# A vision-transformer layer with spiking attention and a mixture of experts on one core: attention sums closed on TensorE, the second normalisation computed from an unscaled product, expert-weight work in another order

## The chip, the core and the metric

One core of a Trainium2 chip. A core has five instruction streams that run side by side and meet at semaphores: TensorE (PE, matrix products into PSUM), VectorE (DVE), ScalarE (ACT), GpSimd (POOL) and SyncE (SP), which here issues most DMA transfers. The metric is the device time of one execution in microseconds; smaller is better.

## What is computed

The reference is one layer of a vision transformer on 16 images: a patch embedding, spiking attention with a residual, and a mixture of experts with a residual. Cut to what matters:

```python
def spike(x):
    return floor(clip(x, 0.0, 4.0) + 0.5)

# patches: x beside four shifted copies, 16x16 patches -> 36 tokens of 128
y = conv(xs, conv_w) + conv_b
y = layernorm(y, eps=1e-3) * gamma + beta
h = y @ dense_w + dense_b
h = concatenate([cls_tok, h])            # 37 tokens per image, 592 in all

# attention: 8 heads of 16
x = layernorm(h, eps=1e-5)
qkv = spike(x) @ Wqkv.T                  # normalised over all tokens
q, k, v = (spike(part) for part in batchnorm(qkv))
attn = spike(einsum('bhnd,bhmd->bhnm', q, k))
out = spike(einsum('bhnm,bhmd->bhnd', attn, v) * hd ** -0.5)
h = h + out @ Wproj.T + bproj

# 8 experts, 128 -> 512 -> 128, the best two per token
x = layernorm(h, eps=1e-6)
gates, idx = softmax over the two largest of x @ router_w
for e in range(8):
    t = relu(x @ w1[e] + b1[e]) @ w2[e] + b2[e]
    y = layernorm(x + t, gamma[e], beta[e])
    out = out + w[e] * y
h = h + out
```

## The kernel before

Activations stand transposed: 128 features on the partitions, 592 tokens along the row, in two halves of 296 (one PSUM bank each); expert results are turned back into five tiles of up to 128 tokens. The five streams are written out by hand, each as a list of instructions with waits on counted semaphores, so what stands first on an engine runs first, and an engine that waits holds up all that stands behind it.

In order: the patch embedding as matmuls; three normalisations, each as column sums of squares by matmul (`squares`, L578), an inverse root by five small DVE instructions and one of ACT (`factor`, L1108 to L1113), a diagonal matrix of the result (L1116) and a matmul that spreads it over the features (`spread`, L588); between the first two of them the dense product (L599), scaled on DVE (L1127, L1132). Then `xs`, the QKV product (L619), its statistics over tokens (L1157), q, k and v as small whole numbers, scores (L629), their clipping into `A` (L1252 to L1259), the product with v (L675), which leaves even and odd heads in separate columns that DVE adds with two masks (L1266, L1273) before it clips and rounds them (L1277, L1280), the projection (L685) and the residual (L1287, L1290).

The expert stage is bound by fp32 weights that are cut in two fp32r parts, high and low, for exact products. For every expert e the weights w1 have their first row subtracted (POOL `first_row_off`, L441, which needs `head`, the first rows of a pair of experts copied to all partitions by a 512 KB DMA of SP, `pair_head`, L333), the high part is rounded by ACT (`high_first`, L846) and the low one is the remainder (`low_first`, L445 on POOL, L1090 on DVE). SP then lays the bias over the first row (`bias_rows`, L340), and the expert's first product waits for it (`s_row`). For w2, ACT takes row means (`means`, L839), `centre_second` subtracts them (L425 on POOL, L1095 on DVE), and `high_second` (L850) and `low_second` (L431, L1101) cut it. Two heads (experts 4 and 6 with their neighbours) go out only after four `first_row_off`, since they take the place of the first two.

PE runs `first(e, f)` (L721) and `second(e, f)` (L742) for four pieces f of each expert, the next expert's first products ahead of this one's last second products, and at the end of each expert `turn_back` (L753). ACT and DVE make the ReLU in two parts (`high`, L968; `low`, L1328), DVE closes the sum (`close_sum`, L1348), computes each token's factor (`finish`, L1355 to L1364) and weighs it (`weigh`, L1380), and POOL adds it up (`add`, L436). The gates W (to L1390) are computed by DVE while the first expert runs; `gate_ok` tells POOL. ACT copies the transposed gates `wT` (L1015) for a later matmul that adds the betas. At the end DVE makes the last two experts' terms, POOL adds one of them (L499), and DVE closes `acc` (L1424). `stay_awake` (L508) are matmuls without use that fill PE's waits.

## Time and profile before

| | us |
|---|---|
| median of 3 runs | 142.26 (142.11 to 142.68) |
| the profiled execution | 142.04 |
| its span, first to last instruction | 140.2 |
| PE busy in the span | 123.5 (88%) |
| DVE busy | 100.9 (72%) |
| ACT busy | 80.3 (57%) |
| POOL busy | 64.3 (46%) |

The profiled execution has 1.84 us outside its span, and its mean granted TensorE clock is 0.988 of full speed. All starts below count from the start of the span. Busy shares are means over very different stages, and PE's holds the matmuls of `stay_awake` too; which engine is waited for is read from each stage.

### The profile page before, as it was taken

The numbers are of one execution on the slowest core, as the hardware profiler recorded it, in microseconds if no ns is written. First come the engines' busy times: TensorE is split into PE (matmuls) and PEld (weight loads), VectorE is DVE, ScalarE is ACT, GpSimd is POOL, SyncE is SP. The second block draws the span as 40 slices with busy tenths as digits, with TensorE's granted clock in tenths as the row PEclk, the third lists the DMA queues.
The fourth block names the chain that finished last, engine by engine and source line by source line (L and its number), as shares of the span: only waits on it lengthen the run. The fifth ranks groups of instructions, "written<-read, shape, count | busy, mean of one in ns | idle before, by whom it ended". The sixth has DMA issues, their size and how long they took to land.

```text
span 140.2 us, 2892 instructions
## 1 busy us (share of the span) xinstructions
PE 123.5 (88%) x1009; PEld 111.2 (79%) x1009; DVE 100.9 (72%) x281; ACT 80.3 (57%) x262; POOL 64.3 (46%) x68
## 2 busy tenths in 40 slices
PE   4999998999899988777999969998899999999900
PEld 4999785679879967666989959997898999989800
DVE  5057793237699998988984634968789696967983
ACT  0434354078794859788636566676474858384500
POOL 8957503105212038204447893098492816063540
PEclk9999999999999999999999999999999999999995
DMA  5999926999991001700000000000000000000003
GB/s 133 250 302 251 276 75 205 143 350 299 277 323 61 0 5 49 224 36 0 0 5 0 2 4 1 5 2 0 1 0 1 5 0 0 0 0 5 2 0 89
DMA packets 10685, 11.85 MB, mean 85 GB/s; under 512 B 1239, under 2 KB 8286, under 8 KB 10478
## 3 DMA queue, kind: packets, MB, share of 16 engines
q1 hardware_dynamic: 9922, 11.18, 29.2%
q10 hardware_dynamic: 396, 0.36, 1.1%
q0 software_dynamic: 352, 0.12, 0.4%
...
## 4 chain that ended last, share of the span: by engine, by line
PE 64%; DVE 23%; ACT 8%; issue 3%; DVEq 0%; POOL 0%; ACTq 0%
PE PS L721 17%; PE PS L742 17%; PE PS L508 11%; PE PS L560 6%; PE PS L753 3%; PE PS L588 3%; DVE hs L1328 2%; PE PS L578 2%; ACT XT L819 2%; PE PS L599 2%; DVE f_s L1358 1%; DVE f_s L1360 1%; ACT hs L968 1%; PE PS L525 1%; DVE bnst L1157 1%
## 5 line engine op out<-in xcount | busy, mean ns | idle before, releaser
L721 PE MATMUL PS<-X3p,parts 128*128 128x296 f32 x192 | 31.8, 307 | 2.5 <-DVE hs L1328 1.4
L1328 DVE SCALAR_TENSOR_TENSOR hs<-PS,hs 128x592 fp32r<-128x592 f32 x32 | 24.7, 772 | 12.6 <-ACT hs L968 12.5
L968 ACT ACTIVATE hs<-PS 128x592 fp32r<-128x592 f32 x32 | 21.3, 666 | 21.6 <-PE PS L742 18.9
L742 PE MATMUL PS<-hs,parts 128*128 128x296 f32 x192 | 31.9, 303 | 0.1
L721 PEld LDWEIGHTS PS<-X3p,parts 128*128 128x128 f32 x192 | 27.2, 188 | 5.0 <-DVE hs L1328 3.2
L742 PEld LDWEIGHTS PS<-hs,parts 128*128 128x128 f32 x192 | 27.5, 189 | 0.7 <-issue 0.5
L508 PE MATMUL PS<-cst 128*128 128x128 f32 x164 | 20.5, 278 | 0.4 <-DVE A L1252 0.4
L508 PEld LDWEIGHTS PS<-cst 128*128 128x128 f32 x164 | 19.1, 192 | 0.8 <-DVE A L1252 0.5
L436 POOL TENSOR_TENSOR acc<-acc,sq 128x640 f32<-128x640 f32 x6 | 9.3, 1558 | 19.4 <-DVE sq L1380 19.4
L441 POOL TENSOR_TENSOR raw<-raw,head 128x512 f32<-128x512 f32 x8 | 10.2, 1276 | 14.3 <-DVE kvs L1214 8.5
L431 POOL TENSOR_TENSOR parts<-cen,parts 128x512 fp32r<-128x512 f32 x7 | 9.0, 1291 | 8.8 <-PE PS L588 7.4
L973 ACT ACTIVATE junk<-PS 128x128 bf16<-128x128 f32 x35 | 9.2, 286 | 2.0 <-PE PS L753 2.0
L560 PE MATMUL PS<-XT,wkc 128*128 128x512 f32 (+3 forms) x32 | 9.5, 436 | 0.4 <-ACT XT L819 0.4
L508 PE MATMUL PS<-twos 128*128 128x128 f32 x48 | 8.1, 351 | 1.8 <-DVE twos L1044 1.8
L839 ACT ACTIVATE spare<-raw 128x128 bf16<-128x128 f32 x32 | 9.4, 296 | 0.2
L508 PEld LDWEIGHTS PS<-twos 128*128 128x128 f32 x48 | 7.9, 264 | 1.8 <-DVE twos L1044 1.8
L1348 DVE SCALAR_TENSOR_TENSOR ysum<-PS,vecC,X 128x296 f32<-128x296 f32 x16 | 7.6, 519 | 2.3 <-PE PS L742 2.3
L560 PEld LDWEIGHTS PS<-XT,wkc 128*128 128x128 f32 (+1 forms) x32 | 5.2, 190 | 4.6 <-issue 4.5
L1380 DVE SCALAR_TENSOR_TENSOR sq<-PS,frw,gbc 128x128 f32<-128x128 f32 x30 | 8.3, 343 | 0.0
L445 POOL TENSOR_TENSOR parts<-raw,parts 128x512 fp32r<-128x512 f32 x6 | 7.6, 1280 | 0.6 <-ACT parts L846 0.6
L973 ACT ACTIVATION_READ_ACCUMULATOR junk<-PS 128x1 f32 x35 | 7.7, 219 | 0.0
L425 POOL TENSOR_TENSOR cen<-raw,w2m 128x512 f32<-128x512 f32 x6 | 6.3, 1043 | 2.3 <-DVE W L1390 2.3
...
## 6 DMA issues: line engine op xcount, KB each, us to landing
raw<-in_L_ffn_w_dram SPq DMA_DIRECT2D x8, 512.0 KB, 8.7
head<-in_L_ffn_w_dram SPq DMA_DIRECT2D x4, 512.0 KB, 7.1
...
gbc<-in_L_ffn_gamma_dram SPq DMA_DIRECT2D x1, 512.0 KB
...
```

The source lines that it names most:

```text
L431: nc.gpsimd.tensor_tensor(parts[:, e, 3, :], cen[:, e % 2, :], parts[:, e, 2, :].bitcast(F32), ALU.subtract).then_inc(w2_low, 1)
L436: nc.gpsimd.tensor_tensor(acc[:, :, :], acc[:, :, :], last_g, ALU.add).then_inc(acc_ok, 1)
L441: nc.gpsimd.tensor_tensor(raw[:, 0, e, :], raw[:, 0, e, :], head[:, e % 4, :], ALU.subtract).then_inc(w1_sub, 1)
L508: nc.tensor.matmul(PS[:, bank, BANK - 128:BANK], w, w, start=True, stop=True)
L560: mm = nc.tensor.matmul(PS[:, 6 + n, 0:b - a], wkc[0:rows, k, :], XT[0:rows, k, a:b], start=(at == 0), stop=(at == 7))
L721: mm = nc.tensor.matmul(PS[:, first_bank(e, f) + n, 0:TOK // 2], w[i], X3p[:, j, HALVES[n]], start=(i + j == 0), stop=(j == 1))
L742: mm = nc.tensor.matmul(PS[:, 4 + n, 0:TOK // 2], w[i], hs[:, j, f, HALVES[n]], start=(f + i + j == 0), stop=(f == FT - 1 and j == 1))
L839: m = nc.scalar.activation(spare[:, f, :], raw[:, 1, e, 128 * f:128 * f + 128], ACT.Identity, scale=1.0 / D, accum_out=w2m[:, e, f:f + 1])
L968: nc.scalar.activation(in_halves(hs[:, 0, f, :]), halves(first_bank(e, f)), ACT.Relu).then_inc(hi_ok, 1)
L973: nc.scalar.activation(junk[:, t, :], tile5(bank, t), ACT.Square, accum_out=ssq[:, t:t + 1]).then_inc(ssq_ok, 1)
L1328: nc.vector.scalar_tensor_tensor(in_halves(hs[:, 1, f, :]), halves(first_bank(e, f)), 0.0, in_halves(hs[:, 0, f, :]).bitcast(F32), ALU.max ...
L1380: y = nc.vector.scalar_tensor_tensor(to[:, t, :], tile5(bank, t), frw[:, t:t + 1], gbc[:, e, :], ALU.mult, ALU.mult)
```

## The change

It touches every stage behind the convolution.

1. *Second normalisation.* The dense product is made once without the diagonal scaling of the first normalisation; its squares are summed by matmul before that scale is spread, and DVE combines sums, scale and bias in small instructions (`kv`, `kk`, `n_q` to `n_m`). The cls column and the layout by image stand in the tensors from the start, so h1 is one product in place. The remainders of Wqkv (`qkv_rest`) and of Wproj (`proj_rest`) are made on DVE, by POOL before.
2. *Attention.* k's last part and q's odd heads are rounded on ACT; the late scores are copied by ACT (`late_s`) and clipped by DVE in one instruction; v stands with zeros for the heads of the other parity and scaled, so that even and odd heads add up in PSUM (64 matmuls a round, twice as many of half the width), and DVE clips and rounds each round in two instructions.
3. *Expert weights.* POOL has a fixed list in place of a loop; `low_first` of experts 0 and 1 goes to POOL and `low_second(1)` to DVE; row means come in pieces between other work of ACT; the copy `wT` moves ahead on ACT; `add(1)`, `add(2)` and the weight work of experts 6 and 7 wait for the factor of an expert (`ffac`). SP sends the head of experts 4 and 5 after two `first_row_off`, the rows of experts 0 and 1, and, after four, the head of 6 and 7 and the rows from expert 2 on.
4. *End.* `turn_back(6)` stands before `second(7, 0)`; expert 6's last factor stands before `close_sum(7)`; POOL's last two additions (L499) become one of DVE, 128 x 640.

```diff
-            sp.wait_ge(w1_sub, 4)
-            pair_head(4)
-            pair_head(6)
             sp.wait_ge(b1_high, 1)
             sp.wait_ge(b1_low, 1)
-            bias_rows(0, 4)
-            for e in range(4, E):
+            sp.wait_ge(w1_sub, 2)
+            pair_head(4)
+            bias_rows(0, 2)
+            sp.wait_ge(w1_sub, 4)
+            pair_head(6)
+            for e in range(2, E):
...
-            remainder(0)
             first_row_off(0)
+            first_row_off(1)
+            pool.wait_ge(diag_ok, 6)
+            low_first(0)
             pool.wait_ge(qkv_ps, 1)
-            first_row_off(1)
-            pool.wait_ge(spike_ok, 7)
+            low_first(1)
+            pool.wait_ge(os_ok, 2)
+            low_second(0)
+            pool.wait_ge(bc_ps, 3)
             first_row_off(2)
-            first_row_off(3)
-            pool.wait_ge(av_ps, 1)
-            low_first(2)
-            low_first(3)
-
-            pool.wait_ge(bc_ps, 3)
-            low_second(1)
             for half in range(2):
                 pool.wait_ge(x3_part, half + 1)
                 nc.gpsimd.memset(X3p[0:1, 1, HALVES[half]].bitcast(F32), 0.0).then_inc(x3_low, 1)
@@ -466,10 +476,39 @@
             nc.gpsimd.tensor_tensor(gs[:, 3, :], cst[:, C_E:C_E + 1].to_broadcast([128, TILES]), gs[:, 2, :],
                                     ALU.pow).then_inc(gexp, 1)
             pool.wait_ge(gate_ok, 1)
+            low_first(2)
             pool.wait_ge(w2_low, 2)
             centre_second(2)
+            first_row_off(3)
+            low_second(2)
+            low_first(3)
+            centre_second(3)
             first_row_off(4)
+            first_row_off(5)
+            low_second(3)
+            low_first(4)
+            low_first(5)
+            centre_second(4)
+            first_row_off(6)
+            low_second(4)
             pool.wait_ge(acc_ok, 2)
+            add(0)
+            centre_second(5)
+            first_row_off(7)
+            pool.wait_ge(ffac, 2)
+            low_first(6)
+            low_second(5)
+            add(1)
+            centre_second(6)
+            pool.wait_ge(ffac, 3)
+            low_first(7)
+            low_second(6)
+            add(2)
+            centre_second(7)
+            pool.wait_ge(ffac, 4)
+            low_second(7)
+            add(3)
+            add(4)
 
             def inverse_root(e):
...
-            pool.wait_ge(acc_ok, E)
-            for tiles in (slice(0, 3), slice(3, TILES)):
-                nc.gpsimd.tensor_tensor(acc[:, tiles, :], acc[:, tiles, :], diag[:, tiles, :], ALU.add).then_inc(acc_ok, 1)
...
+            pe.wait_ge(dense_ok, 2)
+            pe.wait_ge(y_ok, 1)
+            dense(1, 0)
+            pe.wait_ge(c0_ok, 1)
...
+            pe.wait_ge(u_sb, 2)
+            for t in range(TILES):
+                mm = nc.tensor.matmul(PS[:, 7, t:t + 1], h0[:, 1, 128 * t:128 * t + 128], c0[:, 1:2], start=True, stop=True)
+            mm.then_inc(b_ps, 1)
+            for t in range(TILES):
+                if t in (0, 2):
+                    pe.wait_ge(sq_ok, 3 + t // 2)
+                mm = nc.tensor.matmul(PS[:, 6, t:t + 1], ysum[:, 128 * t:128 * t + 128], ones[:, :], start=True, stop=True)
+            mm.then_inc(var_ps, 1)
...
-
-            squares(2, 6)
-            stay_awake(5, 7)
-            spread(2, 4)
-            stay_awake(6, 7)
-
+            pe.wait_ge(wt_sb, 1)
+            dense(0, 0)
+            spread(2, 2)
+            dense(0, 1)
+            stay_awake(3, 7)
...
-                        for hp in range(4):
-                            mm = nc.tensor.matmul(
-                                PS[32 * hp:32 * hp + 32, 2 * rnd + half, 2 * NT * p:2 * NT * p + 2 * NT],
-                                vtok[rows, pr, 32 * hp:32 * hp + 32], A[rows, hp, pr, :], start=True, stop=True)
+                        for odd in range(2):
+                            for hp in range(4):
+                                at = PAIRS * D * odd + D * pr + 32 * hp
+                                mm = nc.tensor.matmul(PS[32 * hp:32 * hp + 32, 2 * rnd + half, NT * p:NT * p + NT],
+                                                      vtok[rows, at:at + 32], A[rows, hp, pr, NT * odd:NT * odd + NT],
+                                                      start=(odd == 0), stop=(odd == 1))
                 mm.then_inc(av_ps, 1)
...
+                if e + 1 == E:
+                    pe.wait_ge(lo_ok, E * FT - 1)
+                    turn_back(E - 2, 0)
                 second(e, 0)
                 if e == 1:
                     pe.wait_ge(gate_ok, 1)
@@ -769,9 +814,6 @@
                     for t in range(TILES):
                         mm = nc.tensor.transpose(tile5(6, t, E), W8[:, t, :], ident)
                     mm.then_inc(wT_ps, 1)
-                if e + 1 == E:
-                    pe.wait_ge(lo_ok, E * FT - 1)
-                    turn_back(E - 2, 0)
...
+                elif e == 3:
+                    means(7, (0,))
+                elif e == 4:
+                    means(7, (2,))
                 if e + 1 < E:
                     high(e + 1, 0)
+                    if e == 1:
+                        act.wait_ge(wT_ps, 1)
+                        nc.scalar.copy(wT[:, :], wide(6, PAD)[0:E, :]).then_inc(wT_sb, 1)
                     if 0 < e < E - 2:
...
+            qkv_rest(0)
+            inverse(1, 5)
+            r1 = r_of(1)[5]
+            own.mark(nc.vector.scalar_tensor_tensor(n_q[:, :], r1[:, :], 4.0 / D, r1[:, :], ALU.mult, ALU.mult))
+            dve.wait_ge(k_ps, 1)
+            own.then(nc.vector.tensor_scalar(kv[:, 0:2], PS[:, 1, 0:2], 0.5 / D, EPS[1], ALU.mult, ALU.add))
+            own.then(nc.vector.tensor_tensor(kv[:, 2:3], kv[:, 1:2], kv[:, 0:1], ALU.subtract))
+            own.mark(nc.vector.tensor_scalar(kk[:, :], cst[:, C_CLS:C_CLS + TILES], kv[:, 2:3], kv[:, 0:1], ALU.mult, ALU.add))
+            diagonals(1)
+            dve.wait_ge(b_ps, 1)
+            own.then(nc.vector.scalar_tensor_tensor(n_t[:, :], PS[:, 7, 0:TILES], 4.0 / D, r1[:, :], ALU.mult, ALU.mult))
...
+            dve.wait_ge(v_ok, 2)
+            inverse(2)
+            diagonals(2)
             for half in range(2):
-                bands = slice(half * B * SIDE // 2, (half + 1) * B * SIDE // 2)
...
-            nc.vector.tensor_tensor(wrem[:, 1, :, :], wrem[:, 0, :, :], wpart[:, 1, :, :], ALU.subtract).then_inc(wrem_ok, 1)
+            qkv_rest(1)
...
-            low_first(0)
+            dve.wait_ge(s1_ok, 1)
+            dve.wait_ge(t_sb, 2)
+            dve.wait_ge(h_ok, 4)
+            nc.vector.tensor_tensor(h1[:, :], X3[:, 0:TOK], h0[:, 0, 0:TOK], ALU.mult).then_inc(h0_ok, 1)
...
-            low_first(1)
...
             for rnd in range(2):
-                o = [PS[:, 2 * rnd + half, 0:8 * NT].rearrange("p (r e n) -> p r e n", e=2, n=NT) for half in range(2)]
                 dve.wait_ge(av_ps, rnd + 1)
-                own.mark(nc.vector.tensor_scalar(av0[:, 2 * rnd + 1, :, :], o[1][:, :, 0, :], evens[:, 0:1], TIE,
-                                                 ALU.mult, ALU.add))
-                for half in (1, 0):
-                    if half:
-                        own.wait()
-                    else:
-                        dve.wait_ge(av_even, rnd + 1)
-                    own.mark(nc.vector.scalar_tensor_tensor(av[:, 8 * rnd + half:8 * rnd + 8:2, :], o[half][:, :, 1, :],
-                                                            evens[:, 1:2], av0[:, 2 * rnd + half, :, :], ALU.mult, ALU.add))
-            for half in range(2):
-                dve.wait_ge(dve_own, own.n - (1 if half else 2))
-                own.mark(nc.vector.tensor_scalar(av2[:, HALVES[half]], spk[:, HALVES[half]], CAP, RNE, ALU.min, ALU.add))
-            for half in range(2):
-                dve.wait_ge(dve_own, own.n - 1 + half)
-                nc.vector.tensor_scalar(os_[:, HALVES[half]], av2[:, HALVES[half]], RNE, None, ALU.subtract).then_inc(os_ok, 1)
-
-            centre_second(0)
-            centre_second(1)
+                own.then(nc.vector.tensor_scalar(spk[:, HALVES[rnd]].rearrange("p (r h n) -> p h r n", h=2, n=NT),
+                                                 PS[:, 2 * rnd:2 * rnd + 2, 0:4 * NT].rearrange("p h (r n) -> p h r n", n=NT),
+                                                 TIE, CAP, ALU.add, ALU.min))
+                nc.vector.tensor_scalar(os_[:, HALVES[rnd]], spk[:, HALVES[rnd]], RNE, RNE, ALU.add,
+                                        ALU.subtract).then_inc(os_ok, 1)
+
...
+            centre_second(1)
             factor(3, 0)
...
+            low_second(1)
...
             weigh(E - 3).then_inc(zg_ok, 1)
+            finish_power(E - 2)
             close_sum(E - 1)
-            finish_power(E - 2)
             own.mark(weigh(E - 2, 0, diag))
+            dve.wait_ge(acc_ok, E)
+            own.wait()
+            own.mark(nc.vector.tensor_tensor(diag[:, :, :], diag[:, :, :], acc[:, :, :], ALU.add))
             dve.wait_ge(beta_ps, 1)
             own.wait()
-            nc.vector.tensor_tensor(diag[:, :, :].rearrange("p t d -> p (t d)"), wide(4, PAD),
-                                    diag[:, :, :].rearrange("p t d -> p (t d)"), ALU.add).then_inc(zg_ok, 1)
+            own.mark(nc.vector.tensor_tensor(diag[:, :, :].rearrange("p t d -> p (t d)"), wide(4, PAD),
+                                             diag[:, :, :].rearrange("p t d -> p (t d)"), ALU.add))
             finish(E - 1, E - 3)
             dve.wait_ge(ffac, E)
```

Three places of the order. First SP, from the first head that waits to the first rows of single experts; `head` rows are the 512 KB copies, `parts<-b1_row` the bias rows. Before:

```order
L333 DMA head<-in_L0_ffn_w1_dram 128x2x512 [waits w1_sub]
L333 DMA head<-in_L0_ffn_w1_dram 128x2x512
L340 DMA parts<-b1_row 1x4x512 [waits w1_high,w1_low,b1_low,b1_high]
L340 DMA parts<-b1_row 1x4x512
L340 DMA parts<-b1_row 1x16x32 [waits w1_low,w1_high]
L340 DMA parts<-b1_row 1x16x32
L340 DMA parts<-b1_row 1x16x32 [waits w1_low,w1_high]
```

After:

```order
L351 DMA head<-in_L0_ffn_w1_dram 128x2x512 [waits w1_sub,b1_low,b1_high]
L358 DMA parts<-b1_row 1x2x512 [waits w1_low,w1_high]
L358 DMA parts<-b1_row 1x2x512
L351 DMA head<-in_L0_ffn_w1_dram 128x2x512 [waits w1_sub]
L358 DMA parts<-b1_row 1x16x32 [waits w1_low,w1_high]
L358 DMA parts<-b1_row 1x16x32
L358 DMA parts<-b1_row 1x16x32 [waits w1_low,w1_high]
```

The rows of the first four experts were two DMAs behind both heads; now those of experts 0 and 1 stand between the heads, and those of expert 2 behind the second one.

Then POOL, from its first `first_row_off` (`raw<-raw,head`) to just behind the gates (`gate_ok`); `parts<-raw` is `low_first`, `parts<-cen` `low_second`, `cen` `centre_second`. Before:

```order
L441 TENSOR_TENSOR raw<-raw,head 128x512 [waits s_head_0,s_w1_0]
L441 TENSOR_TENSOR raw<-raw,head 128x512 [waits s_head_0,s_w1_0,qkv_ps]
L441 TENSOR_TENSOR raw<-raw,head 128x512 [waits s_head_1,s_w1_1,spike_ok]
L441 TENSOR_TENSOR raw<-raw,head 128x512 [waits s_head_1,s_w1_1]
L445 TENSOR_TENSOR parts<-raw,parts 128x512 [waits w1_high,av_ps]
L445 TENSOR_TENSOR parts<-raw,parts 128x512 [waits w1_high]
L431 TENSOR_TENSOR parts<-cen,parts 128x512 [waits w2_high,bc_ps]
L463 MEMSET X3p 1x296 [waits x3_part] x2
L466 TENSOR_TENSOR gs<-cst,gs 128x5 [waits gap]
L425 TENSOR_TENSOR cen<-raw,w2m 128x512 [waits w2m_ok,s_w2_1,w2_high,w2_low,gate_ok]
```

After:

```order
L454 TENSOR_TENSOR raw<-raw,head 128x512 [waits s_head_0,s_w1_0] x2
L458 TENSOR_TENSOR parts<-raw,parts 128x512 [waits w1_high,diag_ok]
L458 TENSOR_TENSOR parts<-raw,parts 128x512 [waits w1_high,qkv_ps]
L444 TENSOR_TENSOR parts<-cen,parts 128x512 [waits w2_high,os_ok]
L454 TENSOR_TENSOR raw<-raw,head 128x512 [waits s_head_1,s_w1_1,bc_ps]
L473 MEMSET X3p 1x296 [waits x3_part] x2
L476 TENSOR_TENSOR gs<-cst,gs 128x5 [waits gap]
L458 TENSOR_TENSOR parts<-raw,parts 128x512 [waits w1_high,gate_ok]
L438 TENSOR_TENSOR cen<-raw,w2m 128x512 [waits w2m_ok,w2_high,s_w2_1,w2_low]
L454 TENSOR_TENSOR raw<-raw,head 128x512 [waits s_head_1,s_w1_1]
```

The fourth `first_row_off`, for which the second head and all behind it on SP wait, stood ahead of the attention product and now stands behind the gates and two other instructions.

Last DVE, from the last clipping of scores to the third normalisation's inverse root (`r_v`, now `r0_1`). Before:

```order
L1259 TENSOR_SCALAR A<-PS 128x2x222 [waits sc_ps]
L1266 TENSOR_SCALAR av0<-PS,cst 128x148 [waits av_ps]
L1273 SCALAR_TENSOR_TENSOR spk<-PS,cst,av0 128x4x37 [waits dve_own]
L1273 SCALAR_TENSOR_TENSOR spk<-PS,cst,av0 128x4x37 [waits av_even]
L1266 TENSOR_SCALAR av0<-PS,cst 128x148 [waits av_ps]
L1273 SCALAR_TENSOR_TENSOR spk<-PS,cst,av0 128x4x37 [waits dve_own]
L1273 SCALAR_TENSOR_TENSOR spk<-PS,cst,av0 128x4x37 [waits av_even]
L1277 TENSOR_SCALAR av2<-spk 128x296 [waits dve_own] x2
L1280 TENSOR_SCALAR os<-av2 128x296 [waits dve_own] x2
L1095 TENSOR_TENSOR cen<-raw,w2m 128x512 [waits w2m_ok] x2
L1287 SCALAR_TENSOR_TENSOR Hc<-PS,vecC,Hc 128x296 [waits proj_ps] x2
```

After:

```order
L1372 TENSOR_SCALAR A<-late_s 128x4x222 [waits late_sb]
L1170 TENSOR_TENSOR cen<-raw,w2m 128x512 [waits w2m_ok]
L1377 TENSOR_SCALAR spk<-PS 128x2x4x37 [waits av_ps]
L1380 TENSOR_SCALAR os<-spk 128x296 [waits dve_own]
L1377 TENSOR_SCALAR spk<-PS 128x2x4x37 [waits av_ps]
L1380 TENSOR_SCALAR os<-spk 128x296 [waits dve_own]
L1386 SCALAR_TENSOR_TENSOR Hc<-PS,vecC,Hc 128x296 [waits proj_ps] x2
L1390 SCALAR_TENSOR_TENSOR H<-PS,vecT,H 128x592 [waits h_ok,proj_ps]
L1170 TENSOR_TENSOR cen<-raw,w2m 128x512 [waits w2m_ok]
```

Between the attention product (`av_ps`) and the projection's residual (`proj_ps`) ten instructions and two of `cen` stood; four stand there now, one `cen` is ahead of the product and one behind the residual.

## Rows read from the trace of the kernel before

**Rows 1.** Page, part 4: shares of the chain that ended last, by engine
```profile
PE 64%; DVE 23%; ACT 8%; issue 3%; DVEq 0%; POOL 0%; ACTq 0%
```

**Rows 2.** Chain of waits, normalisations and QKV (start, us, what)
```profile
38.01 1.40 PE PS L588 x10
...
41.16 0.60 DVE parts L1090
```

**Rows 3.** Timeline of DVE, 28 to 41 us (start, us, line, operation, tiles, idle before)
```profile
29.75 0.17 DVE L1108 TENSOR_SCALAR r_v<-PS 128x5 f32<-128x5 f32 x1 [4.00 <-PE PS L578]
...
38.26 0.82 DVE L1136 TENSOR_TENSOR wrem<-wrem,wpart 128x640 f32<-128x640 f32 x1
39.43 0.84 DVE L1143 SCALAR_TENSOR_TENSOR spk<-Hc,PS 128x296 f32<-128x296 f32 x2 [0.34 <-PE PS L588]
```

**Rows 4.** Timeline of SP, 20 to 62 us
```profile
21.61 0.47 SPq L333 DMA_DIRECT2D head<-in_L_ffn_w_dram  x1
...
54.05 0.88 SPq L333 DMA_DIRECT2D head<-in_L_ffn_w_dram  x2
```

**Rows 5.** Timeline of all engines, 92.5 to 99.2 us
```profile
93.38 0.95 DVE L1348 SCALAR_TENSOR_TENSOR ysum<-PS,vecC,X 128x296 f32<-128x296 f32 x2
...
95.08 1.28 POOL L441 TENSOR_TENSOR raw<-raw,head 128x512 f32<-128x512 f32 x1
...
95.80 0.58 DVE L1358 TENSOR_TENSOR f_s<-f_s 128x5 f32<-128x5 f32 x1
...
96.32 1.28 POOL L445 TENSOR_TENSOR parts<-raw,parts 128x512 fp32r<-128x512 f32 x1
...
96.42 1.21 DVE L1360 TENSOR_TENSOR f_s<-f_s 128x5 f32<-128x5 f32 x1
...
98.79 0.67 PE L721 MATMUL PS<-X3p,parts 128*128 128x296 f32 x3 [1.23 <-DVE hs L1328]
```

**Rows 6.** Timeline of DVE, 54 to 66 us
```profile
54.31 0.37 DVE L1266 TENSOR_SCALAR av<-PS,cst 128x148 f32<-128x148 f32 x1
...
57.84 1.28 DVE L1095 TENSOR_TENSOR cen<-raw,w2m 128x512 f32<-128x512 f32 x2
...
61.41 0.16 DVE L1108 TENSOR_SCALAR r_v<-PS 128x5 f32<-128x5 f32 x1
```

**Rows 7.** Timeline of PE, 53 to 64 us
```profile
53.81 0.33 PE L675 MATMUL PS<-A,vtok 37*32 37x74 bf16 x32
```

**Rows 8.** Timeline of POOL, 64 to 84 us
```profile
72.03 1.04 POOL L425 TENSOR_TENSOR cen<-raw,w2m 128x512 f32<-128x512 f32 x1 [2.32 <-DVE W L1390]
```

**Rows 9.** Timeline of PE, 76 to 85 us
```profile
76.24 2.06 PE L721 MATMUL PS<-X3p,parts 128*128 128x296 f32 x12
...
84.31 0.77 PE L753 MATMUL PS<-cst,ysum 128*128 128x128 f32 x5 [1.38 <-ACT h L1015]
```

**Rows 10.** Windows of all engines, 54 to 58 us (last three: PEclk, DMA share, GB/s)
```profile
54.00:58.00 4.00, 3.28 (x86) 2.81 (x59) 3.52 (x12) 3.91 (x19) 2.53 (x3) 1.00 0.54 132
```

**Rows 11.** DMA view, issues (count, KB each, median us to landing)
```profile
head<-in_L_ffn_w_dram SPq DMA_DIRECT2D x4, 512.0 KB, 7.1
...
parts<-b_row SPq DMA_DIRECT2D x8, 2.0 KB, 1.7
```

**Rows 12.** Timeline of all engines, 129 to 140 us
```profile
130.23 1.50 DVE L1371 TENSOR_TENSOR frw<-f_s,W 128x5 f32<-128x5 f32 x1
...
132.07 1.38 PE L798 MATMUL PS<-dgam,ysum 128*128 128x128 f32 x10
...
134.15 1.68 POOL L499 TENSOR_TENSOR acc<-acc,diag 128x384 f32<-128x384 f32 x2 [2.46 <-DVE diag L1416]
134.27 0.89 DVE L1358 TENSOR_TENSOR f_s<-f_s 128x5 f32<-128x5 f32 x1
135.20 0.65 DVE L1360 TENSOR_TENSOR f_s<-f_s 128x5 f32<-128x5 f32 x1
```

**Rows 13.** Windows of all engines, 136 to 137 us
```profile
136.00:137.00 1.00, 0.00 (x0) 0.00 (x0) 0.67 (x4) 0.00 (x0) 0.00 (x0) 0.89 0.00 0
```

410 lines of the change are left out of this document (227 added, 183 removed).

## The prediction

> **What bounds the kernel now.** I began with the chain of waits as shares: PE carries 64% of it, DVE 23%, ACT 8% [rows 1]. It is a mean over two kinds of stage. From the convolution to the first expert product PE mostly waits for chains of small DVE and ACT work, and each microsecond taken from these chains is one of the end. Behind that PE works almost without a break, and only its waits count: 1.38 us for ACT's copy L1015 [rows 9], 1.23 us for DVE [rows 5]. At the end PE is done and DVE runs alone [rows 12]. So I read the timelines of DVE for the front and the end, and those of PE, POOL and SP for the experts.
>
> A second thing shows in these timelines: small DVE instructions that become very long. L1358 and L1360 work on 5 columns, for which L1108 takes 0.16 to 0.17 us [rows 3, 6], yet they took 0.58 and 1.21 us, and ended 0.02 and 0.03 us behind the POOL instruction that was running [rows 5]. At the end it happens again, 0.89 and 0.65 us, with 1.50 us for L1371 [rows 12]. They have two inputs in SBUF; L1348, with one input in PSUM, took 0.95 us for two while POOL worked on past it [rows 5]. So I count every two-input DVE instruction that meets a POOL tensor-tensor as held until that ends.
>
> **The change part by part.** Terms are against the profiled execution, 142.04 us, which is 0.2 below the median of the runs, 142.26.
>
> *Normalisations and QKV: 0.0.* The first inverse root starts now at 29.75 and `spk` at 39.43, behind a spread of 1.40 [rows 2, 3]. After the change the second variance needs no second round over all tokens, but about 25 instructions in one DVE chain, from `ksq` to the second `diag`, at about 0.2 us each with their gaps: 5.3 us from `r_v` to the spread. When that chain starts depends on POOL. The first `head` is issued at 21.61 and heads take 7.1 us as a median [rows 4, 11], so at about 29 POOL starts two `first_row_off` in a row, 1.28 us each [rows 5], until about 31.7. DVE's `ksq` and `qkv_rest(0)` (two SBUF inputs) fall in that time; held, they let `r_v` start at about 32.3. Then 32.3 + 5.3 + 1.4 = 39.0 for the end of the spread, and `qkv_rest(1)`, which meets POOL's `low_first(0)`, puts `spk` at about 39.9: +0.45. Behind the QKV product one whole-row product for h1, 0.82 by the row of a 128x640 sum [rows 3], stands on the path where `low_first(0)` took 0.60 [rows 2]: +0.2. Off the path goes DVE's `low_first(1)`, as long as that: −0.65. Together 0.0. Not held, `r_v` starts at about 30.9 and `qkv_rest(1)` costs only itself: −1.8. The upper bound is a third hold of 1.28.
>
> The Trainium skill (SBUF — State Buffer, "SBUF: two separate sides") says that DVE and GpSimd share a port pair as an exclusive lock, which a two-SBUF-input DVE instruction and a GpSimd one that reads SBUF hold whole, the other blocking. The trace agrees (1.21 us for 5 columns); by the rule the change pays here the 1.8 us that a free port would give.
>
> *Attention: −2.4.* From L1266 at 54.31 to the end of `os`, just as the two `cen` begin at 57.84, DVE closes the sums in 3.6 us [rows 6]. After it, each round is one clip of 296 columns from PSUM (0.48 by L1348 [rows 5]) and one rounding (about 0.3): 1.6 us for two rounds, −2.0. PE's two rounds of 32 products took 0.33 us each [rows 7]; now 64 of half the width. That is between 0.33 and 0.66 us, and the first round's DVE work hides the second; I take it as covered, at +0.3 if not. Behind `os` the two `cen` (1.28 us) stood ahead of the residual; one moves before the products, one still stands ahead of `r_v`: up to −0.64, and `low_second(0)` goes to POOL, −0.65. Both stand where ACT's squares and PE's sums also take time before `r_v` at 61.41 [rows 6], so I count −0.4 of these 1.3; bounds 0 and −1.3.
>
> *Experts: +0.7.* Five pieces.
> (a) `low_second(1)` on DVE ahead of the gates, 0.64 by half of the two `cen` [rows 6], makes the gates later: POOL passes `gate_ok` at about 72.7 instead of 72.03 [rows 8], and the ReLU behind it holds PE by about +0.5.
> (b) Then POOL does `low_first(2)`, `centre_second(2)`, `first_row_off(3)`: 1.28 + 1.04 + 1.28 [rows 5, 8], so the fourth subtraction ends at 76.3. Only then may SP issue the second head, and only behind it the rows of expert 2. Before, these came much earlier: both heads were issued from 54.05 [rows 4]. `first(2,0)` is the second half of the group at 76.24 [rows 9], about 77.2, or 77.7 with (a). Bounds for the rows' landing: two issues of about 0.5 us behind the head's and 1.7 us as rows take alone [rows 11] give about 79.0; behind the head's data it is later. The core moved 132 GB/s from 54 to 58 [rows 10], 528 KB in 4.0 us from the first issue, so a head of 512 KB is done about 4.0 us behind its issue: 80.3. I take this, since both are on SP's queue: a new stop of PE of 2.6 us (1.3 to, with a head's median of 7.1, 5.7).
> (c) The copy `wT` moves ahead of the work it followed: −1.38 [rows 9].
> (d) `add(1)` and what follows now wait on POOL for the factor of an expert, so they no longer meet `finish(1)` and `finish(2)`: −1.2 [rows 5] and about −0.2.
> (e) POOL is now one expert's work behind, so `first_row_off(6)` probably meets `finish(0)`, clean before: +0.4, like L1358's 0.58 less 0.17.
> +0.5 + 2.6 − 1.38 − 1.4 + 0.4 = +0.7. ACT's means in pieces cost the same instructions; they fit its idle share, and if not, `high` is late by one piece (0.3 to 0.5).
>
> *End: −1.7.* Expert 6's factor is taken before `close_sum(7)`, while PE still multiplies: −1.50 [rows 12]. With POOL's L499 gone, L1358 and L1360 take 0.17: −0.72 and −0.48. The 128x640 sum on DVE costs +0.82 [rows 3], and `turn_back` ahead of `second(7,0)` about +0.2.
>
> Sum: 0.0 − 2.4 + 0.7 − 1.7 = −3.4; 142.04 − 3.4 = **138.6 us**. For this kernel a difference under 0.5% (141.55 to 142.97) can't be told from none.
>
> **The rivals.**
> *The rows pass the head* (or it lands sooner). For it: each row is 2 KB, and alone lands in 1.7 us [rows 11]. Against: nothing in the trace shows a small transfer overtaking a large one. Stop of 1.3 us: 137.3. The Trainium skill (DMA: Bandwidth & Descriptors, "Two DMAs through the same engine are not ordered") says that within one queue of one engine descriptors start in order; by that rule this rival is out and the stop is 2.6, and no run shows it yet.
> *DVE is not held in the normalisations*, if POOL's two subtractions come outside DVE's two-input work. Head landings of 7.1 as a median are loose enough for it: −1.8, 136.8.
> *PE's clock falls at the stop.* In the end PE's last matmuls are over at 133.45 [rows 12], and the granted clock is full until the window at 136, whose mean is 0.89 [rows 13]: it went to the lower of its levels (1.2 of 2.4 GHz) about 3.3 us after PE stopped. With 2.6 us the stop is just under that. If it reaches 3.3 us (+0.7) and the next work runs at half clock, at least a group like that at 76.24 takes 2.06 us more [rows 9], I say 2.6 for it and what stands beside it: 138.6 + 0.7 + 2.6 = 141.9, no change.
> *The rows land late (the other side).* If the head with the rows behind it takes its median of 7.1 us, rows land at 83.5: the stop is 5.7, 3.1 more than taken, and the clock falls: 138.6 + 3.1 + 2.6 = 144.3. It decides from rows that land at about 82.1 on, 5.8 us after the fourth subtraction. For it: half of the four heads were that slow or slower. Against: these shared the engines with other loads or with a second head, and this one is alone.
>
> **How the numbers follow.** Forecast 0.42; rows early 0.16; not held 0.17; the clock falls 0.10; rows late 0.10; the remaining 0.05 is a small mixture near 141. Faster: 0.42 + 0.16 + 0.17 and most of the rest, 0.78; same 0.11; slower 0.11. The range: down to both good cases at their bounds, 135.0, up to 141.6; below lie some 5%, above the late rows and part of the clock case, some 15%.
>
> **What the profile after would show.** Right: `os` ending about 2 us nearer to the product's first round; DVE's `finish` at 0.17 us an instruction in experts 1, 2 and 7; PE's longest wait of the expert stage at `first(2,0)`, released by a DMA of SP, 2 to 3 us; no wait for ACT's `wT`; DVE instructions of 0.5 us or more in the first normalisation that end with POOL's. Wrong: no wait at `first(2,0)`, or one above 3.3 us with a granted clock below 1.0 behind it; small DVE instructions of the normalisations all at 0.17; a new wait of PE for DVE in the scores, which would say that the attention's gain was given back there.

## The result: 1% faster where 2.4% was forecast

The ratio of the changed kernel to the one before is 0.989 (0.986 to 0.993): faster by about 1.5 us of 142, a small change though clear of none by its interval; that is inside the stated range, but far from the 3.4 us forecast. The median of 20 executions is 142.66 us (139.92 to 145.45), that of the kernel before, measured beside it, 142.67 (141.86 to 145.47); the ratio is that of the undisturbed executions of both, 8 of the changed kernel's 20 (139.92 to 141.74), and since the profiled one, 142.78 us with a span of 140.9, is not among them, the account below uses a second profile of the same kernel (the run e9_changed_again, 141.69 us, span 139.9).

From the page of the first profile: the granted clock in 40 slices of the span (9 is 0.9 or more), and the chain that ended last by engine.

```profile
PEclk9999999996589999959999959999999999999965
...
PE 52%; DVE 21%; ACT 10%; DMA 9%; issue 3%; POOL 2%; SPq 1%; DVEq 0%; ACTq 0%; POOLq 0%
```

In the second profile the chain is:

```profile
PE 58%; DVE 20%; ACT 11%; issue 3%; DMA 3%; POOL 1%; DVEq 0%; SPq 0%; ACTq 0%
```

The chain has a new member, DMA, and PE's share fell from 64% [rows 1] to 52 and 58%. In both profiles 3% of the chain is the bias rows, by the page's shares by line; the other 6% of the first are the load of the convolution's weights at the start, which the change does not touch. The clock, which before was full until the last microseconds, falls in four places: in the normalisations, before the third spread, in the expert stage, and at the end.

Where the time went, in starts from the beginning of the span (before, changed in the second profile, difference):

| | before | changed | difference | forecast |
|---|---|---|---|---|
| first closing of an attention sum | 54.31 | 53.23 | −1.1 | 0.0 |
| end of `os` | 57.92 | 54.77 | −3.2 | −2.0 |
| third `r_v` | 61.41 | 57.70 | −3.7 | −2.4 |
| gates W | 71.75 | 68.63 | −3.1 | −1.9 |
| first turn_back | 84.31 | 85.72 | +1.4 | |
| second turn_back | 91.73 | 94.84 | +3.1 | |
| sixth turn_back | 123.02 | 124.28 | +1.3 | −1.7 |
| closing of `acc` | 136.57 | 136.23 | −0.3 | −3.4 |

The front gained more than was forecast, and the end 1.6 of 1.7 us. (The spans of these two single executions differ by 0.3 us where the ratio stands for 1.5: the table says where time was won and lost, the ratio how much was won in all.) Between the gates and the second turn_back 6.2 us are lost. PE's timeline in the second profile shows the place, as in [rows 9]:

```profile
72.82 0.99 PE L763 MATMUL PS<-X3p,parts 128*128 128x296 f32 x6
78.16 1.82 PE L763 MATMUL PS<-X3p,parts 128*128 128x296 f32 x6 [4.35 <-DMA parts<-b_row]
79.78 1.68 PE L784 MATMUL PS<-hs,parts 128*128 128x296 f32 x6
81.26 1.27 PE L815 MATMUL PS<-cst,W 128*8 128x128 f32 x5
82.18 1.25 PE L763 MATMUL PS<-X3p,parts 128*128 128x296 f32 x6
83.26 0.98 PE L784 MATMUL PS<-hs,parts 128*128 128x296 f32 x6
...
85.72 0.71 PE L795 MATMUL PS<-cst,ysum 128*128 128x128 f32 x5
```

PE stands 4.35 us at `first(2,0)` until a DMA of the bias rows lands; the last line is the first turn_back. SP's lines and, in the second block, POOL's ahead of it, where L454 is the fourth `first_row_off`:

```profile
72.48 0.37 SPq L351 DMA_DIRECT2D head<-in_L_ffn_w_dram  x1
72.96 3.18 SPq L358 DMA_DIRECT2D parts<-b_row  x4
```

```profile
68.91 1.29 POOL L458 TENSOR_TENSOR parts<-raw,parts 128x512 fp32r<-128x512 f32 x1 [2.92 <-DVE W L1491]
70.16 1.04 POOL L438 TENSOR_TENSOR cen<-raw,w2m 128x512 f32<-128x512 f32 x1
71.16 1.29 POOL L454 TENSOR_TENSOR raw<-raw,head 128x512 f32<-128x512 f32 x1
```

The fourth `first_row_off` ends at 72.45, the head goes out at 72.48 and the rows right behind it, in their turn at 72.96 (the four are the rows of experts 2 and 3), and PE starts at 78.16, 5.7 us after the subtraction. From issue to landing the head and expert 2's two rows took, as medians:

```profile
head<-in_L_ffn_w_dram SPq DMA_DIRECT2D x1, 512.0 KB, 5.2
parts<-b_row SPq DMA_DIRECT2D x2, 2.0 KB, 4.4
```

The windows of the stop, in us, with the busy time of PE, PEld, DVE, ACT and POOL and then PEclk, DMA share and GB/s (the first two are the head's: 1.0 us from its issue without a byte, then its 512 KB):

```profile
72.48:73.48 1.00, 1.00 (x9) 1.00 (x8) 0.53 (x1) 0.95 (x2) 1.00 (x1) 1.00 0.00 0
73.48:77.30 3.82, 0.33 (x3) 0.08 (x1) 1.89 (x4) 1.24 (x5) 3.82 (x5) 0.80 0.62 141
...
73.80:75.00 1.20, 0.01 (x1) 0.00 (x0) 1.15 (x3) 1.15 (x5) 1.20 (x2) 1.00 0.60 191
75.00:76.00 1.00, 0.00 (x0) 0.00 (x0) 0.42 (x1) 0.09 (x1) 1.00 (x2) 0.87 0.80 143
76.00:77.00 1.00, 0.00 (x0) 0.00 (x0) 0.00 (x0) 0.00 (x0) 1.00 (x1) 0.50 0.63 113
77.00:78.00 1.00, 0.00 (x0) 0.00 (x0) 0.00 (x0) 0.00 (x0) 1.00 (x2) 0.50 0.07 16
```

The DMA engines are busy to 77; the clock is at 0.50 from within the window at 75 on, and still while PE works again, so that the two groups L763 and L784 behind the stop take 1.82 and 1.68 us where they take 0.98 to 1.09 at full clock. From W to the first turn_back 17.09 us pass, 12.56 before. What the stop and the half clock cost is read against e1 below, the same program but for the place of the rows: there 10.73 us pass, 6.4 less, which is 4.35 for the stop and 2.0 for the half clock behind it. The kernel before needs 1.8 more than e1, and 1.38 of that is its wait for the copy `wT`, which is gone.

### The profile page after: what moved, and what is told of

Read it like the earlier page. It is cut to its first block, busy times and chain, and to the rows that moved or that the text cites. A ratio compares the mean times of both kernels' runs of the same rounds, so it can differ in the third digit from the quotient of the medians.

```text
span 140.9 us, 2972 instructions
## 1 busy us (share of the span) xinstructions
PE 124.4 (88%) x1025; PEld 112.5 (80%) x1025; DVE 99.6 (71%) x288; ACT 81.9 (58%) x269; POOL 63.5 (45%) x67
## 4 chain that ended last, share of the span: by engine, by line
PE 52%; DVE 21%; ACT 10%; DMA 9%; issue 3%; POOL 2%; SPq 1%; DVEq 0%; ACTq 0%; POOLq 0%
PE PS L763 14%; PE PS L784 13%; PE PS L585 7%; DMA wsh<-in_L_tok_conv_w_dram 6%; PE PS L613 5%; DVE hs L1428 4%; DMA parts<-b_row 3%; PE PS L618 2%; PE PS L795 2%; ACT hs L1025 2%; ACT junk L1030 2%; ACT XT L861 2%; PE PS L840 2%; ACT pre L973 1%; DVE wk L1151 1%
## 5 line engine op out<-in xcount | busy, mean ns | idle before, releaser
L763 PE MATMUL PS<-X3p,parts 128*128 128x296 f32 x192 | 32.2, 310 | 6.3 <-DMA parts<-b_row 4.4
L763 PEld LDWEIGHTS PS<-X3p,parts 128*128 128x128 f32 x192 | 27.6, 191 | 8.6 <-issue 4.6
L784 PE MATMUL PS<-hs,parts 128*128 128x296 f32 x192 | 32.1, 307 | 0.1
L784 PEld LDWEIGHTS PS<-hs,parts 128*128 128x128 f32 x192 | 28.2, 193 | 0.3 <-issue 0.3
L458 POOL TENSOR_TENSOR parts<-raw,parts 128x512 fp32r<-128x512 f32 x8 | 10.3, 1282 | 16.3 <-DVE diag L1197 4.9
L533 PE MATMUL PS<-cst 128*128 128x128 f32 x104 | 13.6, 281 | 0.7 <-ACT pre L973 0.7
L454 POOL TENSOR_TENSOR raw<-raw,head 128x512 f32<-128x512 f32 x8 | 10.5, 1322 | 7.8 <-PE PS L613 5.7
L533 PEld LDWEIGHTS PS<-cst 128*128 128x128 f32 x104 | 12.7, 195 | 1.3 <-ACT pre L973 0.9
L533 PE MATMUL PS<-twos 128*128 128x128 f32 x48 | 7.3, 327 | 1.8 <-DVE twos L1120 1.8
L533 PEld LDWEIGHTS PS<-twos 128*128 128x128 f32 x48 | 7.2, 241 | 1.8 <-DVE twos L1120 1.8
L613 PE MATMUL PS<-diag,twos 128*128 128x128 f32 x30 | 7.2, 428 | 0.2
```

The costliest lines, as they stand in the source:

```text
L454: nc.gpsimd.tensor_tensor(raw[:, 0, e, :], raw[:, 0, e, :], head[:, e % 4, :], ALU.subtract).then_inc(w1_sub, 1)
L458: nc.gpsimd.tensor_tensor(parts[:, e, 1, :], raw[:, 0, e, :], parts[:, e, 0, :].bitcast(F32), ALU.subtract).then_inc(w1_low, 1)
L533: nc.tensor.matmul(PS[:, bank, BANK - 128:BANK], w, w, start=True, stop=True)
L613: mm = nc.tensor.matmul(tile5(bank, t), twos[:, :], diag[:, t, :], start=True, stop=True)
L763: mm = nc.tensor.matmul(PS[:, first_bank(e, f) + n, 0:TOK // 2], w[i], X3p[:, j, HALVES[n]], start=(i + j == 0), stop=(j == 1))
L784: mm = nc.tensor.matmul(PS[:, 4 + n, 0:TOK // 2], w[i], hs[:, j, f, HALVES[n]], start=(f + i + j == 0), stop=(f == FT - 1 and j == 1))
```

## The experiments

All edits are made on the changed kernel where nothing else is said. Ratios are to the kernel before on the same chip.

**e1_rows_first**, the rows of expert 2 ahead of the second head:

```diff
             pair_head(4)
             bias_rows(0, 2)
+            bias_rows(2, 3)
             sp.wait_ge(w1_sub, 4)
             pair_head(6)
-            for e in range(2, E):
+            for e in range(3, E):
```

> The bias rows of expert 2 go out before the second head, as soon as low_first(2) is done; all else is as changed. Theory A (the rows behind the head hold PE): the 4.4 us stop at first(2,0) vanishes, rows land about 2 us after issue, the half clock behind the stop (about 1.8 us) too, and the time falls by 4 to 6 us against the changed kernel, to about 0.95 of the kernel before. Rival (another late producer stands right behind the rows, so the stop only moves to it): the time falls by less than 1.5 us and PE waits elsewhere in experts 1 and 2.

Ratio 0.945 (0.939 to 0.952). The timeline of SP, below it that of PE to the first turn_back, and of DVE the line of the gates W:

```profile
70.15 1.20 SPq L358 DMA_DIRECT2D parts<-b_row  x2
72.35 0.38 SPq L351 DMA_DIRECT2D head<-in_L_ffn_w_dram  x1
```

```profile
72.69 2.06 PE L764 MATMUL PS<-X3p,parts 128*128 128x296 f32 x12
...
79.24 0.71 PE L796 MATMUL PS<-cst,ysum 128*128 128x128 f32 x5
```

```profile
68.51 0.20 DVE L1492 TENSOR_TENSOR W<-g 128x40 f32<-128x40 f32 x1
```

The rows go out before the head, PE does not stop (the two groups `first(1,3)` and `first(2,0)` are one piece of 12 products again), and from 73 to 79 us the granted clock is 1.00. W starts at 68.51 and the first turn_back at 79.24, the 10.73 us used above. Theory A holds with its full price, 0.989 to 0.945 or some 6 us; no other producer stood behind the rows.

**e2_awake** and **e3_rows_awake**, wide work between the one-column products (e3 with the rows first):

```diff
             squares(1, 5)
+            pe.wait_ge(wt_sb, 1)
+            dense(0, 0)
...
             pe.wait_ge(u_sb, 2)
+            stay_awake(2, 3)
...
             mm.then_inc(b_ps, 1)
+            stay_awake(2, 3)
...
             spread(1, 4)
-            pe.wait_ge(wt_sb, 1)
-            dense(0, 0)
+            stay_awake(2, 3)
             spread(2, 2)
...
+            stay_awake(2, 4)
             for which, bank in ((4, 6), (3, 4)):
...
             mm.then_inc(lg_ps, 1)
-            stay_awake(2, 2)
-            spread(3, 2)
...
             mm.then_inc(h2t_ps, 1)
-            stay_awake(2, 4)
+            stay_awake(1, 2)
+            spread(3, 2)
+            stay_awake(4, 4)
```

> Wide work and a few matmuls without use are put between the one-column products of the second and third normalisation (the dense product of the other half and the transposes of H stand earlier); rows as changed. Theory B (lost clock takes what the front gained): the granted clock stays 1.00 from 28 to 64 us, the spreads take 1.4 us in place of 2.3 to 2.5, the QKV product starts about 1.3 us earlier, first(0,0) about 2.3 us earlier, and the time falls by 1.5 to 2.5 us. Rival (the chains of DVE set these stages whatever the clock): the first expert product is less than 0.7 us earlier.

> Both edits of the other two. Theories A and B together: about 7 us under the changed kernel, 0.93 to 0.94 of the kernel before. If only A holds, as the rows alone; if only B, 2 us under the changed one.

e2: 0.988 (0.983 to 0.994), against 0.989 for the changed kernel: no difference that can be measured. e3: 0.943 (0.936 to 0.951), against 0.945 for e1: none either. In the normalisations (32 to 39 us) the clock averages 0.76 in e2, as it does unedited in the second profile, and 1.00 in e3, though both have the same edits in this stage; the windows of e2 and, second, of e3, with PEclk third from the end:

```profile
32.00:39.00 7.00, 7.00 (x50) 7.00 (x50) 5.40 (x26) 5.00 (x19) 1.45 (x2) 0.76 1.02 312
```

```profile
32.00:39.00 7.00, 6.73 (x57) 6.42 (x57) 6.15 (x26) 5.40 (x20) 1.70 (x2) 1.00 0.97 299
```

So these edits do not decide the clock there, though in e3 it held. And what it is worth without them is small: e1, with the clock at 0.76 from 32 to 39, starts `spk` at 39.16, e3 with full clock at 38.99, and the first expert product starts at 61.97 and 61.81. DVE's chain sets that stage, as theory B's rival said. With the added wide work the half clock costs more: in e2 DVE waits 0.81 us for PE, and `spk` starts at 39.98. In the profile of the 142.78 us execution the third spread too was done at half clock, and from `r_v` to X 4.1 us passed in place of 3.1; that is the most that the front lost to it in any profile here.

**e4_rows_act**, the rows of expert 2 from ACT's queue while the head is in flight:

```diff
                     if e == 0:
                         high_first(3)
+                        act.wait_ge(w1_low, 3)
+                        for k in range(2):
+                            nc.scalar.dma_start(parts[0:1, 2:3, k, :] ..., b1_row[2:3, k, :] ...).then_inc(s_row[2], 16)
...
             pair_head(6)
-            for e in range(2, E):
+            for e in range(3, E):
```

> The rows of expert 2 are issued by ACT's queue about when SP would, while the second head is in flight; all else as changed. If waiting behind the head in the same queue makes them late: they land about 2 us after issue, near 77.5 us, and the stop falls from 4.4 to about 2 us. If the head's load on the DMA engines makes them late: they land with the head, near 79 us, and the stop stays over 3.5 us.

One execution, 141.07 us. In three blocks SP's head, ACT's two issues and PE's line:

```profile
72.21 0.37 SPq L351 DMA_DIRECT2D head<-in_L_ffn_w_dram  x1
```

```profile
72.23 0.61 ACTq L1092 DMA_DIRECT2D parts<-b_row  x1
...
72.87 0.60 ACTq L1092 DMA_DIRECT2D parts<-b_row  x1
```

```profile
78.20 1.64 PE L763 MATMUL PS<-X3p,parts 128*128 128x296 f32 x6 [4.64 <-DMA parts<-b_row]
```

The rows were issued 0.0 and 0.7 us behind the head, on a queue of their own, and PE waited 4.64 us: they were as late as behind it on SP's. The DMA view shows the two queues, first from 72.2 to 75.7 us with the times to landing, then from 75.7 to 77.5 (packets, MB, share of 16 engines):

```profile
q1 hardware_dynamic: 197, 0.40, 52.0%
...
head<-in_L_ffn_w_dram SPq DMA_DIRECT2D x1, 512.0 KB, 5.5
parts<-b_row ACTq DMA_DIRECT2D x2, 2.0 KB, 5.2
```

```profile
q1 hardware_dynamic: 139, 0.13, 41.8%
q10 hardware_dynamic: 64, 0.00, 2.4%
```

q1 carries SP's transfers and q10 ACT's rows. Until 75.7, 3.5 us after the first of them was issued, q10 moved no packet, while 0.40 MB of the head went through; all its 64 packets followed in the next 1.8 us. Standing in the same queue is not what holds the rows; the load ahead on the DMA engines is. (It is one execution, so its time is not compared.)

**e11_head_split**, the second head as two DMAs of 256 KB with expert 2's rows between them:

```diff
-            pair_head(6)
-            for e in range(2, E):
-                bias_rows(e, e + 1)
+            for e in (6, 7):
+                nc.sync.dma_start(head[:, e % 4:e % 4 + 1, :], w1[e:e + 1, 0, :].partition_broadcast(128)).then_inc(s_head[3], 16)
+                bias_rows(e - 4, e - 3)
+            for e in range(4, E):
+                bias_rows(e, e + 1)
...
-                pool.wait_ge(s_head[e // 2], 16)
+                pool.wait_ge(s_head[e // 2], 32 if e >= 6 else 16)
```

> The changed kernel with the second head as two DMAs of one expert, 256 KB each, and expert 2's rows between them. If the bytes of the head ahead set the landing: the rows land about 2.5 us after the first half's issue, the stop falls from 4.4 to about 2 us, the clock may hold, ratio 0.95 to 0.97. If rows need the rings empty whatever is ahead, or the second half counts too: the stop stays above 3.5 us, ratio over 0.98.

Ratio 0.975 (0.968 to 0.982). SP's timeline, and PE's below it:

```profile
73.63 0.35 SPq L381 DMA_DIRECT2D head<-in_L_ffn_w_dram  x1
74.08 1.18 SPq L358 DMA_DIRECT2D parts<-b_row  x2
75.31 0.58 SPq L381 DMA_DIRECT2D head<-in_L_ffn_w_dram  x1
```

```profile
77.20 1.06 PE L765 MATMUL PS<-X3p,parts 128*128 128x296 f32 x6 [2.24 <-DMA parts<-b_row]
```

Half the bytes ahead, and PE starts 3.6 us after the head's issue in place of 5.7, with a stop of 2.24 us in place of 4.35: the bytes ahead set the landing. The granted clock stays at 1.00 behind this stop. The ratio is above the expected 0.95 to 0.97; in this profile W comes 1.2 us later than in the second one (69.79 and 68.63), ahead of what was edited.

**e5_ffac1**, on e3: POOL waits for the first factor.

```diff
             centre_second(4)
+            pool.wait_ge(ffac, 1)
             first_row_off(6)
```

> On top of rows first and the filled normalisations, POOL waits for the first factor (ffac 1) before first_row_off(6). If POOL's tensor-tensor instructions hold finish(0) on DVE (0.76 and 1.11 us for 5 columns in the changed kernel), finish(0) takes 0.17 us an instruction, PE's wait of 1.3 us for DVE in expert 2 goes, and the time falls by 1.2 us, ratio near 0.935. Rival (ACT or PE is late there anyway): PE's wait stays above 0.8 us, or moves.

Ratio 0.941 (0.935 to 0.948): below e3's 0.943, but not beyond the intervals. In the trace the step is plain. In the second profile of the changed kernel, POOL's timeline and, below, DVE's at the first `finish`, as in [rows 5]:

```profile
89.48 1.28 POOL L454 TENSOR_TENSOR raw<-raw,head 128x512 f32<-128x512 f32 x1
91.06 1.27 POOL L444 TENSOR_TENSOR parts<-cen,parts 128x512 fp32r<-128x512 f32 x1 [0.30 <-ACT parts L902]
```

```profile
90.01 0.77 DVE L1459 TENSOR_TENSOR f_s<-f_s 128x5 f32<-128x5 f32 x1
...
91.24 1.12 DVE L1465 SCALAR_TENSOR_TENSOR frw<-f_s,W 128x5 f32<-128x5 f32 x1
```

L1459 ends at 90.78, with POOL's 90.76; L1465 at 92.36, with 92.33. In e5 both take 0.16 to 0.17 us, PE's longest wait for DVE falls from 1.3 to 0.3 us, and from the first turn_back to the second 7.57 us pass (79.71 to 87.28) in place of 9.11 in e3 (79.07 to 88.18): −1.5 us. The ratio shows less of it, 0.3 us against e3 where 1.2 was expected; e5's profile comes to the first turn_back 0.6 us later than e3's, ahead of what was edited.

**e6_before_tail**, the kernel before with the changed end alone (the edits in the PE, POOL and DVE lists that the change's point 4 names, and the wait for a factor ahead of POOL's last `add`).

> The kernel before with the end of the changed one alone: turn_back(6) ahead of second(7,0), expert 6's factor ahead of close_sum(7), POOL's last two additions as one of DVE. By the prediction the time falls by 1.7 us, ratio 0.988; by the rival that DVE's added sum and the wait for POOL's power eat it, by less than 0.7 us, ratio over 0.995.

Ratio 0.987 (0.980 to 0.995), 1.8 us: the forecast's 1.7, within an interval of 0.7 to 2.8 us.

**e7_no_hold**, on e3: POOL's first weight work behind the normalisations; **e8_all**, e7 with e5's wait.

```diff
+            pool.wait_ge(wrem_ok, 2)
             first_row_off(0)
             first_row_off(1)
-            pool.wait_ge(diag_ok, 6)
+            pool.wait_ge(h0_ok, 3)
             low_first(0)
-            pool.wait_ge(qkv_ps, 1)
             low_first(1)
```

(and on ACT `high_first(0)` moves down to `high_first(1)`).

> On top of rows first and the filled normalisations, POOL makes its first two first_row_off behind qkv_rest(1) and low_first(0), low_first(1) behind the product for h1, so that no POOL work runs beside DVE's two-input work of the first two normalisations. If DVE is held by POOL there: L1187 takes 0.17 in place of 0.56, qkv_rest(1) 0.45 in place of 1.1, spk starts 0.8 to 1.0 us earlier and so does what follows; ratio near 0.936. Rival (the hold is not from POOL or another chain sets spk): spk moves by less than 0.3 us.

> Rows first, the filled normalisations, the wait for ffac 1 and POOL behind the normalisations together. If the gains add up: 2 us under the kernel with rows first and filled normalisations, ratio near 0.93; if the stages absorb each other, not under that kernel's 0.943 by more than 0.5%.

e7: 0.952 (0.945 to 0.958), e8: 0.944 (0.937 to 0.951): e7 is above e3's 0.943 (0.936 to 0.951), with intervals that overlap, and not near the 0.936 expected, and e8 is no faster than e3. The timeline of DVE in e7, and POOL's below it:

```profile
37.66 0.55 DVE L1221 TENSOR_TENSOR wrem<-wrem,wpart 128x384 f32<-128x384 f32 x1
38.12 0.83 DVE L1265 SCALAR_TENSOR_TENSOR spk<-Hc,PS 128x296 f32<-128x296 f32 x2
38.87 2.16 DVE L1269 TENSOR_SCALAR spk<-spk 128x296 f32<-128x296 f32 x2
```

```profile
38.29 2.56 POOL L455 TENSOR_TENSOR raw<-raw,head 128x512 f32<-128x512 f32 x2 [10.82 <-DVE wrem L1221]
```

`qkv_rest(1)` (L1221) takes 0.55 in place of 1.10 and `spk` starts at 38.12, 0.9 sooner than in e3, as expected. But then the two instructions of L1269 take 2.16 us where they take 0.52 in e3, to 41.03, just behind the end of POOL's two subtractions at 40.85: 1.6 us given back. Each of the two took longer than the 0.3 us of a free one, 0.86 and 1.37 us. L1269 has one tensor input only, so the hold is not limited to two-input instructions.

**e10_low_first_late**, on e5: only `low_first(0)` goes behind the product for h1. **e12_best**: the same, and `close_sum(7)` again ahead of expert 6's last factor.

```diff
-            pool.wait_ge(diag_ok, 6)
+            pool.wait_ge(h0_ok, 3)
             low_first(0)
...
-            finish_power(E - 2)
             close_sum(E - 1)
+            finish_power(E - 2)
```

> On top of rows first, the filled normalisations and the wait for ffac 1, low_first(0) alone moves behind the product for h1; the two first_row_off stay early. If POOL's low_first(0) holds qkv_rest(1): that takes 0.45 to 0.55 in place of 1.1 us, spk starts 0.6 us earlier, and, with no POOL work beside L1269 (held for 2.16 us where the subtractions stood there), the gain stays: ratio 0.936 to 0.938. If the gain is given back behind spk as there: 0.941 or more.

> All edits that paid: rows first, filled normalisations, the wait for ffac 1, low_first(0) behind the product for h1; and close_sum(7) again ahead of expert 6's last factor, so that DVE does not wait for POOL's power there. If low_first(0) held qkv_rest(1): it takes 0.45 to 0.55 in place of 1.1 us here, and spk starts 0.6 us after it sooner than in the kernel with the wait for ffac 1. If the wait for the power held close_sum: it starts about 0.5 us nearer to PE's last products. Ratio 0.933 to 0.938; 0.941 or more if neither is worth its time.

e10: 0.938 (0.931 to 0.945); its profiled execution took 290.71 us, so no profile of it is read. e12: 0.932 (0.927 to 0.937), a median of 133.68 us: faster than the kernel before by 6.8% and than the changed kernel by more than 5%. The timeline of DVE in e12:

```profile
37.73 0.55 DVE L1222 TENSOR_TENSOR wrem<-wrem,wpart 128x384 f32<-128x384 f32 x1
38.20 0.83 DVE L1266 SCALAR_TENSOR_TENSOR spk<-Hc,PS 128x296 f32<-128x296 f32 x2
38.94 0.53 DVE L1270 TENSOR_SCALAR spk<-spk 128x296 f32<-128x296 f32 x2
```

`qkv_rest(1)` takes 0.55 and nothing behind it is held; `spk` starts at 38.20, in e5 at 39.35, of which 0.55 is the hold and 0.37 a wait for PE in e5. The edit at the end brought nothing to see: DVE then waits 0.23 us for POOL's sum instead, and from the end of the last expert product the rest takes as long (5.0 us in e5, 5.1 in e12).

**e9_changed_again** is the changed kernel unedited, whose profile is used above.

> The changed kernel once more, nothing edited, for a profile beside the experiments and a second ratio. Expected: ratio 0.985 to 0.993; the stop at first(2,0) again 4 to 5 us with half clock behind it; in the normalisations the clock may fall or not, which moves first(0,0) by less than 1.5 us.

Ratio 0.990 (0.980 to 1.000), a stop of 4.35 us with half clock behind it: as expected.

## Why the prediction was wrong

The direction and the places were right; one term was less than half of what it cost, and it took most of the gain. That the time still lies inside the stated range is in part luck: the experts cost over 4 us more than forecast, and the front gave 1.3 us more.

*Experts (b), the step that failed.* The prediction said that PE would stop at `first(2,0)` for the rows behind the second head, and priced it at 2.6 us: a head done 4.0 us after its issue, from the bytes moved between 54 and 58 us [rows 10], and a stop shorter than the 3.3 us after which the clock had fallen at the end [rows 12, 13]. The head landed 5.2 us after its issue, PE started 5.7 us after the fourth subtraction, the stop was 4.35 us, and the half clock behind it cost another 2.0. Together 6.4 in place of 2.6, and e1, which takes the stop away, gives back the difference of 0.945 to 0.989, some 6 us. The bytes moved were a poor measure for two reasons that the traces show. The window from 54 to 58 held two heads in flight, which moved 176 GB/s once they moved (55 to 58); the one head alone moved 141, and its last byte came 4.8 us after its issue. And the last byte is not the landing that PE waits for: it came at 77.3, the second row landed at 78.0. The median of heads, 7.1 us [rows 11], stood beside it and was used for the rival only.

The mechanism named there, bytes of the head ahead of the rows, is shown by e11 and e4; that it is the queue is refuted by e4. The Trainium skill (DMA: Bandwidth & Descriptors, "Two DMAs through the same engine are not ordered") has descriptors within one queue of one DMA engine start in order, which fits the late rows of the second profile and the early ones of e1; its section "Queues, rings and completion order" has an engine drain a whole packet of some 9 to 17 descriptors from one queue before it takes the next. A head of 512 KB moves in pieces of 2 KB (0.40 MB in the 197 of e4's first stretch), which is 16 for each of 16 engines if they are spread evenly (an estimate), so that an engine's share may be one such packet, behind which ACT's rows in e4 would wait as they did; no run shows how the pieces are packed.

*The two rivals beside it* had the right mechanism in parts. PE started on the rows 5.7 us after the subtraction, a shade before the 5.8 from which I had the change turn slower, and the clock fell. (The late rows' landing there is 76.3 and 7.1, so 83.4 and not 83.5; nothing hangs on it.) It was still 1% faster; in the table the front's 1.3 us above its forecast are the largest part of what made up for it.

*Experts (e)*: +0.4 forecast for POOL meeting `finish(0)`, +1.7 measured (9.12 us from the first turn_back to the second, 7.42 before); not one instruction but two are held, and PE waits behind them, as e5 shows. Of *(a)* the gates' delay was as said, +0.6 behind `r_v` (forecast +0.5), but of the hold of PE that was to follow only a wait of 0.28 us shows (at 70.25 in the second profile). *(c)* −1.38 and *(d)* −1.8 (forecast −1.4) were as said.

*Normalisations and QKV*: 0.0 forecast, −1.1 measured. The holds are there, L1187 and `qkv_rest(1)` (L1217), in DVE's timeline of the second profile:

```profile
31.46 0.15 DVE L1184 TENSOR_SCALAR r<-PS 128x5 f32<-128x5 f32 x1
...
32.11 0.58 DVE L1187 TENSOR_TENSOR r<-r,r 128x5 f32<-128x5 f32 x1
...
38.03 1.10 DVE L1217 TENSOR_TENSOR wrem<-wrem,wpart 128x384 f32<-128x384 f32 x1
39.06 0.82 DVE L1261 SCALAR_TENSOR_TENSOR spk<-Hc,PS 128x296 f32<-128x296 f32 x2
```

But the chain starts at 31.46, not 32.3: DVE was held only to the end of the first subtraction, not of both, since it got its turn between the two POOL instructions. From there to `spk` the forecast was right, 7.6 us. So `spk` is 0.4 us earlier than before and not 0.45 later. Behind it, to where `pre` is clipped (46.31, before 46.82), 0.1 is gained where the forecast had 0.45 for the three instructions that come and go. The other 0.6 of the 1.1 is won in the scores, between `pre` and the first closing, 6.9 us in place of 7.5; the prediction had no term for them.

*Attention*: the closing took 1.5 us in place of 3.6, −2.1 (forecast −2.0), and −0.6 up to `r_v` (forecast −0.4). *End*: −1.6 in the account, −1.8 alone (forecast −1.7); L1459 and its like take 0.16 to 0.17 us there. That the row wait would be PE's longest in the expert stage, with a DMA of SP as its releaser, was also as written.

I did not price the `stay_awake` matmuls that the change takes out. Their loss shows in the granted clock, but with the rows out of the way it has no price that can be measured: 0.943 in e3, where the clock held, and 0.945 in e1. e2, where it fell in the normalisations all the same, says nothing of it.
